# Causal and latent attention: from one head with transposed probabilities to two heads with keys on partitions

**Profiler page.** The page is one execution under the profiler, slowest core; times in us unless marked ns, Lnnn a source line. Parts: engine busy times, 40 slices in busy tenths (PEclk is TensorE's granted clock), DMA queues, the critical chain, the costliest instruction groups (busy, mean ns, idle before and its releaser), DMA issues.

```text
span 2364.0 us, 33921 instructions
## 1 busy us (share of the span) xinstructions
PE 2040.7 (86%) x11516; PEld 1056.8 (45%) x11532; DVE 1377.4 (58%) x3749; ACT 1094.8 (46%) x2500; POOL 573.8 (24%) x1029
## 2 busy tenths in 40 slices
PE   7887677999989899889889877779999898988998
PEld 2333444545444444446522334445454444444465
DVE  5654874555556665665445547735555566656654
ACT  2554434454545654652134544344545456546421
POOL 2320311232322322320023203212323233223200
PEclk6999779999999999999957998799999999999999
DMA  3000000100001000000030000001000010000000
GB/s 107 1 1 1 1 1 1 43 1 1 1 15 40 1 1 1 1 1 1 9 108 1 1 1 1 1 1 43 1 1 1 8 47 1 1 1 1 1 1 9
DMA packets 24411, 27.05 MB, mean 11 GB/s; under 512 B 2885, under 2 KB 20398, under 8 KB 23726
## 3 DMA queue, kind: packets, MB, share of 16 engines
q1 hardware_dynamic: 24238, 24.83, 3.4%
HBM read 23.77 MB, written 1.05 MB: 11 GB/s over the span
## 4 chain that ended last, share of the span: by engine, by line
PE 30%; DVE 8%; issue 6%; ACT 5%; POOL 1%; POOLq 0%; DVEq 0%; ACTq 0%
PE psum L1076 6%; PE psum L1051 4%; PE psum L1038 3%; DVE negmax L1611 2%; PE psum L969 2%; PE psum L1119 2%; PE psum L941 1%; PE psum L1035 1%; PE psum L1002 1%; PE psum L1168 1%; DVE kp L1603 1%; ACT kp L1336 1%; DVE route L1662 1%; ACT probs L1360 1%; PE psum L978 1%
## 5 line engine op out<-in xcount | busy, mean ns | idle before, releaser
L1868 POOL TENSOR_SCALAR probs<-probs,rden 128x666 f32<-128x666 f32 (+4 forms) x672 | 431.3, 642 | 1149.3 <-DVE rden L1624 1144.9
L1360 ACT ACTIVATE probs<-psum,negmax 128x666 f32<-128x666 f32 (+4 forms) x672 | 405.2, 604 | 648.4 <-DVE negmax L1611 646.4
L1611 DVE TENSOR_REDUCE negmax<-psum 128x1 f32<-128x666 f32 (+4 forms) x672 | 391.3, 583 | 217.8 <-PE psum L1040 97.0
L1051 PE MATMUL psum<-ident,probs 128*128 128x128 f32 (+1 forms) x2368 | 353.0, 282 | 115.2 <-ACT probs_t L1369 45.4
L1076 PE MATMUL psum<-probs_t,v_arena 128*64 128x512 f32 (+4 forms) x1664 | 334.0, 503 | 45.7 <-ACT probs_t L1369 31.6
L1051 PEld LDWEIGHTS psum<-ident,probs 128*128 128x128 f32 (+1 forms) x2368 | 250.0, 137 | 254.8 <-issue 173.1
L1619 DVE COPY probs_t<-psum 128x512 f32<-128x512 f32 (+2 forms) x320 | 193.4, 604 | 172.1 <-PE psum L1051 172.1
L1038 PE MATMUL psum<-kp,qx 128*128 128x128 f32 (+3 forms) x832 | 267.8, 415 | 15.4 <-ACT probs L1360 13.1
L1369 ACT ACTIVATE probs_t<-psum 128x512 f32<-128x512 f32 (+4 forms) x384 | 199.6, 520 | 80.6 <-PE psum L1051 74.9
L1551 DVE TENSOR_REDUCE peaks<-psum 128x4 f32<-128x616 f32 (+2 forms) x160 | 150.5, 947 | 122.0 <-PE psum L890 62.6
L1035 PE MATMUL psum<-kp,qx 128*128 128x512 f16 (+1 forms) x1024 | 188.0, 307 | 2.9 <-ACT probs L1360 2.9
(11 more groups left out here) (253 smaller groups left out, 2669.3 us busy)
## 6 DMA issues: line engine op xcount, KB each, us to landing
w_b<-in_w_e SPq DMA_DIRECT2D x4, 1024.0 KB, 7.6
w_b<-in_w_qkv SPq DMA_DIRECT2D x2, 1536.0 KB, 9.5
w_a<-in_w_kv SPq DMA_DIRECT2D x2, 1024.0 KB, 5.9
x_t<-in_x_t SPq DMA_DIRECT2D x4, 256.0 KB, 3.3
x<-in_x SPq DMA_DIRECT2D x4, 256.0 KB
w_a<-in_w_kvl SPq DMA_DIRECT2D x2, 512.0 KB, 4.5
w_b<-in_w_o SPq DMA_DIRECT2D x2, 512.0 KB, 10.3
w_a<-in_w_ql SPq DMA_DIRECT2D x2, 512.0 KB, 3.7
```

The source lines that it names most:

```text
L1051: mm = pe.transpose(bk[0:n, c:c + P], probs_of(st, ug, t)[:, k0:k0 + n], ident[:, :])
L1360: act.activation(probs_of(st, ug, st.tile(t)), score_slot(st, n)[:, 0:w], ACT.Exp, bias=negmax[:, ug % 2, t:t + 1], accum_out=den[:, ug % ...
L1611: dve.tensor_reduce(negmax[:, ug % 2, t:t + 1], score_slot(st, n)[:, 0:st.keys[st.tile(t)]], AXX, ALU.max, negate=True).then_inc(max_ready ...
L1868: pool.tensor_scalar(pr, pr, rden[:, ug % 2, t:t + 1], 1.0, ALU.mult, ALU.mult).then_inc(probs_ready.sem, 1)
```

**Timings so far.**

| | before |
|---|---|
| profiled execution | 2365.56 us, span 2364.0 us |
| mean granted TensorE clock | 0.937 |
| PE busy | 2040.7 us (86%) |
| PEld busy | 1056.8 us (45%) |
| DVE busy | 1377.4 us (58%) |
| ACT busy | 1094.8 us (46%) |
| POOL busy | 573.8 us (24%) |
| causal masks, first pass | 415.1 to 655.6 us |
| latent scores, first pass | 657.6 to 1050.6 us |

**Reference program.**

```python
def _L1_attn_ref(x, g, b, w_qkv, w_out, b_out):          # causal: mask by frames of 32
    xn = (x - mean) / jnp.sqrt(var + EPS) * g + b
    q, k, v = jnp.split(xn @ w_qkv, 3, axis=-1)           # split into 16 heads of 64
    dots = jnp.einsum('bhqd,bhkd->bhqk', q, k) * scale
    dots = jnp.where(mask[None, None], dots, -jnp.inf)
    attn = jax.nn.softmax(dots, axis=-1)
    out = jnp.einsum('bhqk,bhkd->bhqd', attn, v)
    return out @ w_out + b_out                            # after merging the heads

def _L1_xattn_ref(x, latents, ...):                       # latent: x = context, latents = tokens
    x, lat = layer_norm(x, ...), layer_norm(latents, ...)
    q = lat @ Wq
    k, v = jnp.split(jnp.concatenate([x, lat], axis=1) @ Wkv, 2, axis=-1)
    dots = jnp.einsum('bhid,bhjd->bhij', q, k) * scale
    attn = jax.nn.softmax(dots, axis=-1)
    return jnp.einsum('bhij,bhjd->bhid', attn, v) @ Wout  # after merging the heads

x = _layernorm(x + _L1_attn_ref(x, ...), axis=-1)
x = _layernorm(x + _L1_xattn_ref(ctx_1024, x, ...), axis=-1)
x = _layernorm(x + _L1_ffn_ref(x, ...), axis=-1)
```

**Change tried.** Heads of causal and latent are worked two at a time ("duo"), the two in partitions 0 to 63 and 64 to 127 of one query and one key tile of full f32. A pair is projected with one matmul for queries and one for keys (one more for the context's keys). A first set of scores, queries on partitions, serves the maximum alone. The maxima are split in two bf16 parts and laid out as a row by a matmul ("crest"). A second set of scores has keys on partitions; a bf16 matmul adds the negated maxima to them, ScalarE takes the exponential of both heads in one instruction, and the result goes straight into the matmul with the values. No probabilities are transposed or copied, and no product with the reciprocal is made on them. POOL adds up the exponentials of the key tiles, a matmul with ones sums over partitions, VectorE takes the reciprocal of 128x512, and POOL multiplies the output of the pair with it. The output projection is made in one piece of 512 columns and transposed back. All of it shares three pairs of PSUM banks in a ring, and a new order of windows with a nominal length of 12.0 replaces the slots of these two stages.

```diff
-    causal = [(P, k * P, S, [(t * P, t, k * P, P) for t in range(k, T)]) for k in range(T)]
-    yield Attention("causal", H16, 2, range(H16), [(t + 1) * P for t in range(T)], causal, ...)
-    yield Attention("latent", H16, 2, range(H16), [S + C] * T, lat_tiles, ..., score_banks=2)
+def wide_shapes():
+    yield Wide("causal", [[(0, 0, 0, P), (1, P, 0, 2 * P)], [(2, 0, 0, 3 * P)], [(3, 0, 0, S)]],
+               [[(0, 0, 1, 0, P), (0, 1, 1, P, 2 * P)], [(0, 2, 1, 0, 3 * P)], [(0, 3, 1, 0, S)]],
+               [[(0, 0, 0, S)], [(1, 0, P, S), (3, 3 * P, 3 * P, S)], [(2, 0, 2 * P, S)]])
+    yield Wide("latent", [[(t, 0, 0, S)] for t in range(T)] + [[(t, 0, S, S + C), (t + 1, C, S, S + C)] for t in (0, 2)],
+               [[(0, t, 1, 0, S)] for t in range(T)] + [[(2, t, 2, 0, C)] for t in (0, 2)],
+               [[(k, 0, 0, S)] for k in range(6)])
...
+        for n, (st, j, p) in enumerate(duos):
+            items = len(st.score_packs)
+            for k in range(items):
+                across_put(n, span * k / items, "duo score", st, n, k)
+            across_put(n, span - 0.1, "duo peaks", st, n)
+            if n + 1 < len(duos):
+                across_put(n, 5.2, "duo project", duos[n + 1][0], n + 1, 0)
+                if duos[n + 1][0] is latent:
+                    across_put(n, 7.1, "duo project", latent, n + 1, 1)
+            across_put(n + 1, 1.4, "duo crest", st, n)
+            first, apart, lag = (2.8, 3.1, 3.6) if st is causal else (2.4, 1.6, 2.3)
+            if n + 1 == len(duos):
+                first, apart, lag = 2.4, 0.5, 0.6
+            for k in range(items):
+                across_put(n + 1, first + k * apart, "duo dots", st, n, k)
+                across_put(n + 1, first + k * apart + lag, "duo sum", st, n, k)
+            last = span + first + (items - 1) * apart + lag
+            across_put(n, last + 0.4, "take duo", st, n)
+            across_put(n, last + 1.7, "den", st, n)
+            across_put(n, last + 1.8, "settle", st, n)
...
+                    def duo_score(st, n, item):                      # TensorE
+                        for e, (t, c0, k0, k1) in enumerate(st.score_packs[item]):
+                            for h in range(2):
+                                own = slice(64 * h, 64 * h + 64)
+                                mm = pe.matmul(banks[h][:, c0:c0 + k1 - k0], q[own, t * P:(t + 1) * P], keys[own, k0:k1],
+                                               start=(e == 0), stop=True, skip_group_check=True)
...
+                    def duo_dots(st, n, item):                       # TensorE
+                        for e, (k, c0, q0, q1) in enumerate(st.dot_packs[item]):
+                            k1 = min((k + 1) * P, S + C)
+                            for h in range(2):
+                                own = slice(64 * h, 64 * h + 64)
+                                pe.matmul(banks[h][0:k1 - k * P, c0:c0 + q1 - q0], keys[own, k * P:k1], q[own, q0:q1],
+                                          start=(e == 0), stop=True, skip_group_check=True)
+                            for h in range(2):
+                                own = slice(64 * h, 64 * h + 64)
+                                mm = pe.matmul(banks[h][0:k1 - k * P, c0:c0 + q1 - q0], ones_of[own, 2 * h, 0:k1 - k * P], crests2[own, n % 2, q0:q1],
+                                               start=False, stop=True, skip_group_check=True)
+                        if st is causal:
+                            for k, c0, q0, q1 in st.dot_packs[item]:
+                                for h in range(2):
+                                    mm = pe.matmul(banks[h][:, c0:c0 + P], m_frame[:, :], ident_bf[:, :], start=False, stop=True, skip_group_check=True)
...
+                    def duo_sum(st, n, item):                        # TensorE
+                            for h in range(2):
+                                mm = pe.matmul(sums_bank[64 * h:64 * h + 64, q0:q1], v_wide[0:rows_, k, P * p + 64 * h:P * p + 64 * h + 64], dense[n % 2][0:rows_, h, at:at + q1 - q0],
+                                               start=(item == 0 and e == 0), stop=True, skip_group_check=True)
...
+                    def den(st, n):                                  # TensorE
+                        pe.wait_ge(totals_ready, n + 1)
+                        for h in range(2):
+                            mm = pe.matmul(bk[64 * h:64 * h + 64, q0:S], ones_f[:, :], total[n % 2][:, h, q0:S], start=(q0 == 0), stop=True, skip_group_check=True)
...
+                    def duo_dots(st, n, item):                       # ScalarE
+                        act.activation(dense[n % 2][0:rows_, :, c0:c1], psum[0:rows_, at:at + 2, 0:c1 - c0], ACT.Exp).then_inc(duo_exp, 1)
...
+                    def duo_score(st, n, item):                      # VectorE
+                        for r, t, tiles, c0, w in st.peaks[item]:
+                            ins = dve.tensor_reduce(dst, src, AXX, ALU.max, negate=True)
...
+                    def settle(n):                                   # VectorE
+                        dve.reciprocal(share[n % 2], bk[:, :]).then_inc(misc.free, 1)
...
+                    def add_up(st, n, item):                         # POOL
+                        if item == 0:
+                            return
+                        if st is causal:
+                            if item == 1:
+                                step(pool.tensor_tensor(t[:, :, P:S], e[:, :, P:S], e[:, :, S:2 * S - P], ALU.add))
+                                step(pool.tensor_tensor(t[:, :, 3 * P:S], t[:, :, 3 * P:S], e[:, :, 2 * S - P:2 * S], ALU.add))
+                            else:
+                                pool.tensor_tensor(t[:, :, 2 * P:S], t[:, :, 2 * P:S], e[:, :, 2 * S:2 * S + 2 * P], ALU.add).then_inc(totals_ready, 1)
+                        elif item == 1:
+                            step(pool.tensor_tensor(t[:, :, :], e[:, :, 0:S], e[:, :, S:2 * S], ALU.add))
+                        elif item < 5:
+                            step(pool.tensor_tensor(t[:, :, :], t[:, :, :], e[:, :, item * S:(item + 1) * S], ALU.add))
+                        else:
+                            own = slice(0, C - P)
+                            pool.tensor_tensor(t[own, :, :], t[own, :, :], e[own, :, item * S:(item + 1) * S], ALU.add).then_inc(totals_ready, 1)
+
+                    def settle(n):                                   # POOL
+                        pool.wait_ge(misc.free, misc.at["den", n])
+                        pool.wait_ge(duo_taken, n + 1)
+                        pool.tensor_tensor(o_wide[:, p, :], o_wide[:, p, :], share[n % 2], ALU.mult).then_inc(duo_settled, 1)
```

More of the change, by code:

```diff
@@ L82, in tile @@
     def tile(self, t):
-        return self.nq - 1 - t if self.name == "causal" else t
+        return t
     def head(self, u):
@@ L95, in shapes, with __init__ @@
                     [(0, k, P, k * P, P, 0) for k in range(NKV // P)], wide=NQ)
-    causal = [(P, k * P, S, [(t * P, t, k * P, P) for t in range(k, T)]) for k in range(T)]
[L97 to L102, removed]
+class Wide:
+    def __init__(self, name, score_packs, peaks, dot_packs):
+        self.name, self.H, self.nq = name, H16, T
+        self.score_packs, self.peaks, self.dot_packs = score_packs, peaks, dot_packs
+        self.columns = [0]
+        for pack in dot_packs:
+            self.columns.append(self.columns[-1] + sum(q1 - q0 for _, _, q0, q1 in pack))
+def wide_shapes():
[5 more added lines that the diff above has]
+               [[(k, 0, 0, S)] for k in range(6)])
 class Narrow:
@@ L133, in decoder @@
         self_, cross = narrow_shapes()
-        light, heavy, causal, latent = shapes()
+        light, heavy = shapes()
+        causal, latent = wide_shapes()
         psum = ctx.enter_context(nc.psum_tensor("psum", [P, 8, 512], F32))
@@ L180, in decoder @@
         cols = sb("cols", [P, 16])
-        rows = sb("rows", [1, 3, D])
+        rows = sb("rows", [1, 2, D])
         rb = sb("rb", [P, E8])
@@ L315, in out_lane @@
         def out_lane(st, u):
-            return g_dve if st is latent or (st is causal and u >= st.units - 2) else o_dve
+            return o_dve
         def t_lane(st, u, m):
@@ L333, in values @@
             j, h = st.head(u)
-            v = {"light": v_light[j], "heavy": v_heavy[j]}.get(st.name, v_wide)
+            v = {"light": v_light[j], "heavy": v_heavy[j]}[st.name]
             return lambda k, n: v[0:n, k, 64 * h:64 * h + 64]
         def out_t(st, j):
-            return {"light": o_light[j], "heavy": ho[j]}.get(st.name, o_wide)
-        stages = [light, heavy, causal, latent]
+            return {"light": o_light[j], "heavy": ho[j]}[st.name]
+        stages = [light, heavy]
         heads_before, units_before = {}, {}
@@ L393, in decoder @@
             put(a + 2 - 2 * j, 3 * j, "end2", heavy, j)
[L394 to L405, removed]
+        a = base["heavy"] + heavy.units - 4
+        put(a, 1, "norm", causal, 0)
```

(88 more changed lines are left out.)

354 lines of the change are left out of this document (246 added, 108 removed).

**After the run.** Slower: a run takes 2.0% more time than it did.

The changed kernel takes 2417.84 us (median of 4 runs, 2408.01 to 2422.29) against 2369.31 us before: 1.0205 times as long, 95% interval 1.0134 to 1.0276. It is 2% slower, where 20% faster was forecast. The mean granted clock of the profiled run, the fastest of the four, is 0.937, as before; in the other three it was 0.926 to 0.929.

What follows compares the result with a forecast made beforehand. TensorE was taken to bound both stages. Per pass 16 x 14 + 16 x 9.3 = 373 us plus 25 us gives 398 instead of 638 us; twice 240 us off 2372 gives 1892 us, range 1790 to 2030.

Steps and rivals of the forecast that it cites:

- the price of an f32 product: TensorE in causal and latent: eight half-width f32 matmuls of 512 columns in 1.94 us, so 0.49 us for both heads.
- 21.5 such products: Latent pair on TensorE: projections 2.3, first scores 5.2, second scores 6, values 6, sum 1, output 1; 10.3 us.
- 1.6 us of bf16 work: Latent pair on TensorE: bf16 work on the maxima, added to 10.3 us to give 12 us.
- its margin: Added per pair for little slack and one fixed order: 2 us in latent, 1.1 us in causal; 14 and 9.3 us.
- 13 products and 2 us of masks and maxima: Causal pair on TensorE: about 13 units of 0.48 us plus 2 us of masks and maxima, 8.2 us.
- The transposes that go: TensorE transposes removed: 48 per latent pair and 20 per causal pair, at 8 in 1.09 us.
- The two heads' row halves: Causal and latent: matmuls on 64-row halves expected to overlap, as two on different row groups took 0.32 us together.
- The vector work: Latent pair: ACT exponentials about 1.2 us each, 10 us with copies; DVE maxima 6.7 us, reciprocal 3 us or more.
- The engine that bounds: TensorE bounds both stages: busy 224 of 243 us in causal and 356 of 395 us in latent.
- POOL's addition of 1024 elements: Latent pair: five additions and a product on POOL, 7 us as a lower bound from a one-input pass.
- The borders: Each pass: 25 us for filling, draining and the gaps between batches, on top of 373 us.
- The slower rival: Halves don't overlap, POOL additions hold TensorE: 25 us a latent, 17 us a causal pair; 2430 us; slower 0.03.

**Why the prediction was wrong.**

The main cause of the measured outcome: TensorE (PE in the profile) bounds causal and latent before and after, and the change doesn't make its work smaller: 2145.5 us over the kernel instead of 2040.7. In latent it was busy 356 of 395 us a pass and is now busy 385.5 of 390 us, in causal 224 of 243 us and 224 of 240 us. The transposes that went (108 us a pass) were replaced by scores made twice in f32 (228 us where the old f16 ones took 116). With the first scores (those that serve only the maximum) in bf16 the kernel took 2313.92 us instead of 2417.84, which turns the loss of 2% into a gain of 2%; with latent's POOL additions cut to 8 columns a head, most of its denominator left out, it took 2393.64 us, so POOL was not what held the changed kernel. The two borders of the stages cost some 32 us a pass more than before (13 at the start, 19 at the end), against 9 us saved between them.

**The step that failed: the price of an f32 product.** The prediction took a row of the kernel before, eight f32 matmul instructions of 512 columns in 1.94 us, for eight matmuls, and so 0.49 us for a product of both heads. They are four: each f32 matmul of the program is two instructions in the trace. The cost is 0.97 us by the same row, and the changed kernel shows 1.02 us when a group is counted by its length. The page of the kernel before had the check: 1664 instructions stand at L1076, the value products, where the loops of the program issue 832, while the 2368 at L1051, the transposes, stand for 2368. The prediction counted 21.5 such products for a latent pair. They come to 21.5 x 0.97 = 20.9 us, its 1.6 us of bf16 work make 22.5 us, and the projections of the values, which it left out, are 12 f32 matmuls for every eight pairs, at 0.9 us each (sixteen instructions, eight matmuls, took 7.13 us) another 1.3 us. That is 23.8 us a pair, and 390/16 = 24.4 were measured. The prediction had 12 us of work and 14 us with its margin. For a causal pair its 13 products and 2 us of masks and maxima come to 14.6 us instead of 8.2 (9.3 with its margin), and 240/16 = 15.0 were measured.

The Trainium skill, in "FP8 and Floating Point Precision", section "TensorE Precision Notes", says that true FP32 makes four passes through the array. The trace agrees: from start to start a pair of 512-column f32 products takes 0.97 us and a pair of bf16 ones 0.21 us, 4.6 times less.

**What was right.** The transposes that go were priced well: 6.5 us a latent pair forecast (48 at eight in 1.09 us), 108/15.5 = 6.9 measured (746 transposes in the stretch, 15.5 pairs). The two heads' row halves do overlap: with both heads put on the same rows in the first scores alone the kernel took 2626.83 us instead of 2417.84 (one run). The vector work came as forecast: exponentials of 1024 elements 1.02 us (1.2 expected), maxima of 1024 elements 1.2 us (1.3 expected), the reciprocal of 512 elements 3.35 us (3 us or more). The engine that bounds was named rightly.

**Terms that were mis-sized besides.** POOL's addition of 1024 elements takes 2.35 us, almost twice the lower bound of the prediction (826 ns for 666 elements, so 1.27 us), and its work on a latent pair is 5 x 2.35 + 1.27 = 13.0 us, not 7. That stays hidden under 24 us of TensorE. The Trainium skill's "GPSIMD Engine Reference", section "3.1 Elementwise — side-by-side cycle accounting", has 4497 ns for an f32 add of 2048 elements; the 2.35 us for 1024 here are a little over half of it, so the trace agrees. The borders were set at 25 us a pass; against the kernel before, measured are 13 us more at the start, on top of 2 us of earlier lag, and 19 us more at the end, less 9 us saved in between and some 8 us won back elsewhere.

**The slower rival.** The prediction's way to a slower kernel was row halves that don't overlap and POOL additions that hold TensorE, at 25 us a latent and 17 us a causal pair, 2430 us. The measured 2417.84 us and 24.4 and 15.0 us a pair lie close to it, but by chance: the halves overlap, and POOL's additions did not hold TensorE. Its sum is off too: 16 x 25 + 16 x 17 = 672 us a pass against 638 gives 2440 us, and 2490 us with the 25 us for the borders that the forecast itself adds.

**Would the forecast have come true with a lighter TensorE?** Not by its sum. With both score sets in bf16 the kernel took 2214.84 us, latent still 20.8 us a pair (333.5/16), and with latent's POOL additions cut to 8 columns as well 2089.41 us and 18.1 us (one run each). The additions, harmless at first, then cost 125 us: they block small VectorE operations on the maxima, on which TensorE waits, TensorE also waits for the last addition itself, and its clock is lower (0.93 instead of 0.99). In latent 43 us a pass lie between the two kernels, 16 us of TensorE's busy time for the same instructions and 27 us of its idle time. Of its waits with the additions 13.1 us a pass are for the blocked operation and 10.8 us for the last addition, without them 0.7 us and none.

**What to carry to other kernels.**

Before pricing matmuls from a trace, count: compare the number of instructions at a line with the number that the loops issue, for each data type. An exchange of transposes for recomputed scores is a trade between one-instruction transposes of 0.14 us a block and f32 products of about 1 us for two heads; here it lost 2% with both score sets in f32 and gained 2% with the first set, which serves a maximum alone, in bf16. A new schedule also has to be priced at its borders, where the last unit's chain stands alone.

**What the runs showed of the hardware that was not expected.**

- One f32 matmul of the program is two instructions in the trace (1664 for 832); one f32 transpose (2368 for 2368) and one bf16 matmul are one.
- A small VectorE operation with two SBUF inputs that started inside a POOL addition ended with the addition: on 8 elements two took 1.45 and 2.21 us, and 0.17 and 0.20 us with the additions cut. Operations with one SBUF input were held too: a cast of 8 elements took 0.19 us when it started before an addition and 2.35 us when it started inside one, and in the changed kernel a scalar operation on 128x32 took 1.77 us inside one and 0.18 us outside. Reductions from PSUM (1213 ns for 128x1024 with the additions, 1215 without) were not touched. The Trainium skill's "GPSIMD Engine Reference", section "1. Specifications", names this contention for VectorE instructions with two SBUF inputs or in a 2-port perf mode; the trace agrees for two inputs, and whether the held operations with one input ran in such a mode no run here shows.
- POOL's time did not depend on the number of partitions: an addition of 26x1024 took 2.34 us, one of 128x1024 2.35 us.
- A reciprocal of 128x512 on VectorE takes 3.35 us, where a reduction over 128x1024 takes 1.2 us.
- After one wait of TensorE of 1.31 us the granted clock of the next 8 us was 0.57, and a group of four f32 instructions took 1.97 us; after another wait of the same length the clock stayed at 1.00 and the same group took 1.08 us. With the first scores in bf16 and the additions in place latent's clock was 0.96, without the additions 1.00.
